# A one-hot matrix by node: compared on VectorE from broadcast destinations instead of transposed on TensorE

**Profile.** How to read it: one execution, slowest core, us unless ns; L and a number is a source line. 1 busy time by engine, 2 the same in 40 slices (tenths; PEclk the granted TensorE clock), 3 DMA queues, 4 the chain that set the end, 5 groups by cost and what they waited for, 6 DMA issues and landing times. The chain is left out here.

```text
span 4239.1 us, 86378 instructions
## 1 busy us (share of the span) xinstructions
PE 3897.9 (92%) x26074; PEld 3222.7 (76%) x26075; DVE 2530.0 (60%) x7426; ACT 1710.9 (40%) x3000; POOL 2201.4 (52%) x2105
## 2 busy tenths in 40 slices
PE   7849999999999999999999999958999998689998
PEld 3428888888888888888888888836666666467776
DVE  8946766766766766766776776655555555212222
ACT  1114444444444444444444444425445545322222
POOL 5647666666666666666666666601111121234443
PEclk9969999999999999999999999978888888789999
DMA  8944444444444444444444444524344334255554
GB/s 254 289 146 115 110 112 107 110 111 108 110 112 107 111 111 108 110 111 108 110 111 108 110 111 108 104 85 138 130 139 146 130 131 138 73 157 164 164 166 131
DMA packets 376949, 540.63 MB, mean 128 GB/s; under 512 B 103834, under 2 KB 280243, under 8 KB 376733
## 3 DMA queue, kind: packets, MB, share of 16 engines
q0 software_dynamic: 101376, 296.04, 25.4%
q1 hardware_dynamic: 275517, 243.92, 18.9%
HBM read 387.92 MB, written 154.71 MB: 128 GB/s over the span
## 5 line engine op out<-in xcount | busy, mean ns | idle before, releaser
L317 POOL DMA_INDIRECT xl<-xl_d,idx x1584 | 1673.3, 1056 | 785.6 <-issue 443.6
L468 ACT ACTIVATE s<-psz 128x512 f32<-128x512 f32 x792 | 473.4, 598 | 1133.0 <-PE psz L537 1133.0
L555 PE MATMUL psa<-px,hot 128*128 128x264 f32 x3168 | 838.6, 401 | 5.2 <-DVE px L443 5.2
L548 PEld LDWEIGHTS pss<-att_sb,s 128*128 128x128 f32 x6336 | 772.6, 192 | 11.7 <-ACT s L468 1.1
L548 PE MATMUL pss<-att_sb,s 128*128 128x8 f32 x6336 | 763.5, 247 | 0.7 <-ACT s L468 0.7
L555 PEld LDWEIGHTS psa<-px,hot 128*128 128x128 f32 x3168 | 563.9, 191 | 75.2 <-DVE px L443 5.3
L535 PE MATMUL psz<-hotT,xrp 128*128 128x512 f32 x1584 | 583.6, 449 | 26.2 <-ACT hotT L459 16.2
L537 PEld LDWEIGHTS psz<-ident,xl 128*128 128x128 f32 x3168 | 396.8, 141 | 108.7 <-issue 1.4
L537 PE MATMUL psz<-ident,xl 128*128 128x128 f32 x3168 | 477.0, 273 | 0.0
L443 DVE TENSOR_TENSOR px<-xl,px 128x1536 f32<-128x1536 f32 x264 | 451.5, 1751 | 1.3 <-ACT px L493 1.3
L1480 PE MATMUL x_psy<-wd,x_hT 128*128 x1680 | 400.2, 381 | 0.1
(11 more groups left out here) (232 smaller groups left out, 5266.2 us busy)
## 6 DMA issues: line engine op xcount, KB each, us to landing
H_d<-hrow SPq DMA_DIRECT2D x50, 1024.0 KB, 5.0
xl<-xl_d,idx POOLq DMA_INDIRECT x1584, 3.2
st<-st_d SPq DMA_DIRECT2D x132, 136.0 KB, 2.2
st_d<-new SPq DMA_DIRECT2D x132, 136.0 KB, 1.9
xrw<-xr_d SPq DMA_DIRECT2D x132, 132.0 KB
n_st<-st_d SPq DMA_DIRECT2D x25, 544.0 KB, 6.1
x_row<-routed_d SPq DMA_DIRECT2D x105, 129.0 KB, 2.5
xl_d<-lr SPq DMA_DIRECT2D x25, 528.0 KB
```

What stands on the lines that cost most here:

```text
L317: pool.indirect_dma_start(xl[:, r, j, :], None, xl_d[:, :], bass.IndirectOffsetOnAxis(idx[:, r, j:j + 1], 0)).then_inc(xl_in[r][j // 4], 16)
L468: act.activation(s[:, h, 512 * g:512 * g + 512], psz[:, h, :], ACT.Relu, scale=0.8).then_inc(s_made, 1)
L548: last = pe.matmul(ps_e[:, HEADS * j:HEADS * j + HEADS], s[:, h, P * j:P * j + P], att_sb[:, h, :], start=h == 0, stop=h == 1)
L555: last = pe.matmul(psa[:, 0:HEADS * HS], hot[:, qc, j, :].bitcast(F32), px[:, qc, j, :, :].rearrange("p h f -> p (h f)"), start=j == 0, st ...
```

**Old kernel.**

- time, median of 3 runs: 4240.19 us (4239.15 to 4245.81)
- the profiled execution: 4241.19 us, span 4239.1 us
- busy from 1500 to 2000 us, in the edge stage: TensorE 494.46 us, VectorE 346.65 us, ScalarE 230.76 us, GpSimd 340.78 us of 500 us
- TensorE's granted clock there: 1.00
- DMA there: 0.41 of the 16 engines, 110 GB/s

**Reference program.**

```python
x_l = (x @ Wl + bl).reshape(N, HEADS, OUT_DIM)
x_r = (x @ Wr + br).reshape(N, HEADS, OUT_DIM)
s = jax.nn.leaky_relu(x_l[src] + x_r[dst], NEG_SLOPE)
e = jnp.einsum('ehd,hd->eh', s, att)
m = jax.ops.segment_max(e, dst, num_segments=N)
p = jnp.exp(e - m[dst])
denom = jax.ops.segment_sum(p, dst, num_segments=N)
alpha = p / denom[dst]
out = jax.ops.segment_sum(alpha[:, :, None] * x_l[src], dst, num_segments=N)
```

**Modification.** Each block's destinations are loaded a second time, as one row of 1,536 numbers broadcast to all 128 partitions (`dstb`). VectorE adds the partition's number to `base` (`basep`) and compares `dstb` with it, three times 512 columns, reading with a stride of 12 elements; that writes `hotT` directly. It does so ahead of `hot`. The transposes, their PSUM tile and ScalarE's copy to `hotT` are gone; `hotTb` is copied from `hotT` in SBUF.

```diff
             def load_window(k, r, extra):
                 sp.dma_start(dsti[:, r, :], ...).then_inc(win_in[r], 16)
+                sp.dma_start(dstb[:, r, :], dstv[one(which(k, extra)), :, :].rearrange("o p j -> o (p j)").to_broadcast([P, BLOCK])).then_inc(win_in[r], 16)
...
             def make_hot(k, r, u):
-                dve.wait_ge(win_in[r], 48 * (u + 1))
+                dve.wait_ge(win_in[r], 64 * (u + 1))
...
                 dve.tensor_scalar(rel[:, r, :], dsti[:, r, :], base[:, r, 0:1], None, ALU.subtract).then_inc(rel_made, 1)
+                dve.tensor_tensor(basep[:, r, :], base[:, r, :], pid[:], ALU.add).then_inc(basep_made, 1)
...
                 dve.tensor_tensor(xrp[:, r, 1, :], xrw[:, r, 0:D], xrp[:, r, 0, :], ALU.subtract).then_inc(xrp_made, 1)
+                dve.wait_ge(basep_made, k + 1)
+                if not (isinstance(k, int) and k < 3):
+                    dve.wait_ge(otb_copied, 3 * (k - 2))
+                for g in range(G):
+                    dve.tensor_scalar(hotT[:, r, 512 * g:512 * g + 512].rearrange("p (j e) -> p j e", j=4), dstb[:, r, :].rearrange("p (e j) -> p j e", j=C)[:, 4 * g:4 * g + 4, :],
+                                      basep[:, r, 0:1], None, ALU.is_equal).then_inc(hott_made, 1)
...
         def _(act):
-            def copy_hotT(k, r, u):
-                for g in range(G):
-                    act.wait_ge(ot_tr, 3 * k + g + 1)
-                    if not (isinstance(k, int) and k < 3):
-                        act.wait_ge(z_made, 6 * (k - 2))
-                    act.copy(hotT[:, r, 512 * g:512 * g + 512], psot[:, g, :]).then_inc(ot_copied, 1)
...
                     for g in range(G):
-                        act.copy(hotTb[:, r, 512 * g:512 * g + 512], psot[:, g, :]).then_inc(otb_copied, 1)
+                        act.wait_ge(hott_made, 3 * k + g + 1)
+                        act.copy(hotTb[:, r, 512 * g:512 * g + 512], hotT[:, r, 512 * g:512 * g + 512].bitcast(F32)).then_inc(otb_copied, 1)
...
         def _(pe):
-            def turn_hot(k, r, u):
-                for g in range(G):
-                    pe.wait_ge(hot_made, 3 * k + g + 1)
-                    if not (isinstance(k, int) and k == 0):
-                        pe.wait_ge(otb_copied, 3 * (k - 1) + g + 1)
-                    for c_ in range(4):
-                        last = pe.transpose(psot[:, g, P * c_:P * c_ + P], hot[:, r, 4 * g + c_, :], identr[:])
-                    last.then_inc(ot_tr, 1)
...
                 def z(g, h):
                     if h == 0:
-                        pe.wait_ge(ot_copied, 3 * k + g + 1)
+                        pe.wait_ge(hott_made, 3 * k + g + 1)
```

More of the change, by code:

```diff
@@ L165, in edges @@
         ring = lambda n: [sem(f"{n}{r}") for r in range(RING)]
-        idx = sb("idx", [P, RING, C], I32); dsti = sb("dsti", [P, RING, C], I32); base = sb("base", [P, RING, 1])
+        idx = sb("idx", [P, RING, C], I32); dsti = sb("dsti", [P, RING, C], I32); dstb = sb("dstb", [P, RING, BLOCK], I32); basep = sb("basep", [P, RING, 1]); pid = sb("e_pid", [P, 1]); base = sb("base", [P, RING, 1])
         xrw = sb("xrw", [P, RING, XW]); xrp = sb("xrp", [P, RING, 2, D], F32R); xl = sb("xl", [P, RING, C, XW]); px = sb("px", [P, RING, C, HEADS, HS])
@@ L180, in edges @@
         t2 = sb("t2", [P, HEADS * HS]); ones_and_zeros = sb("ones_and_zeros", [P, C, 3])
-        ident = sb("ident2", [P, P]); identr = sb("identr", [P, P], F32R); ones = sb("ones2", [P, P]); iota = sb("iota2", [P, P])
+        ident = sb("ident2", [P, P]); ones = sb("ones2", [P, P]); iota = sb("iota2", [P, P])
         tab = sb("tab", [1, 2, BLOCKS + EXTRA + 1], I32)
-        psz = ps("psz", [P, 2, 512]); psot = ps("psot", [P, G, 512], F32R); pss = ps("pss", [P, 512]); psv = ps("psv", [P, 512]); psa = ps("psa", [P, 512])
+        psz = ps("psz", [P, 2, 512]); pss = ps("pss", [P, 512]); psv = ps("psv", [P, 512]); psa = ps("psa", [P, 512])
         ps_e = pss[:, 0:96]
@@ L190, in edges @@
         consts = sem("consts2"); cz = sem("cz2"); oz = sem("oz"); attin = sem("attin")
-        hot_made = sem("hot_made"); ot_tr = sem("ot_tr"); ot_copied = sem("ot_copied"); z_made = sem("z_made"); s_made = sem("s_made"); e_made = sem("e_made"); e_copied = sem("e_copied")
+        hot_made = sem("hot_made"); hott_made = sem("hott_made"); basep_made = sem("basep_made"); z_made = sem("z_made"); s_made = sem("s_made"); e_made = sem("e_made"); e_copied = sem("e_copied")
         rel_made = sem("rel_made"); xh_made = sem("xh_made"); xrp_made = sem("xrp_made")
@@ L196, in edges, with nothing @@
         block = ctx.enter_context(nc.Block())
+        def nothing(k, r, u):
+            pass
         def pipeline(eng, slot, first_hot, k0, n):
@@ L270, in slot @@
                             settle()
-                            sp.wait_ge(rel_made, 2 * k)
+                            sp.wait_ge(hott_made, 3 * k)
                             settle()
@@ L306, in _ @@
             pool.iota(iota[:], [[1, P]], base=0, channel_multiplier=0, allow_small_or_imprecise_dtypes=True).then_inc(consts, 1)
+            pool.iota(pid[:], [[0, 1]], base=0, channel_multiplier=1, allow_small_or_imprecise_dtypes=True).then_inc(consts, 1)
             def gathers(k, r, u, free=True):
@@ L340, in _ @@
             dve.wait_ge(cz, 2)
-            dve.tensor_copy(identr[:], ident[:]).then_inc(consts, 1)
             dve.wait_ge(consts, 4)
             def make_hot(k, r, u):
-                dve.wait_ge(win_in[r], 48 * (u + 1))
+                dve.wait_ge(win_in[r], 64 * (u + 1))
                 if not (isinstance(k, int) and k < 3):
@@ L495, in slot @@
                     leaky(2, 1)
-                if a and ahead:
-                    copy_hotT(k + 1, (r + 1) % RING, u + 1 if r == 2 else u)
             act.wait_ge(consts, 4)
-            pipeline(act, slot, copy_hotT, 0, BLOCKS)
+            pipeline(act, slot, nothing, 0, BLOCKS)
             act.wait_ge(attin, 16 * 10)
@@ L502, in _ @@
             with act.If(more > 0):
-                pipeline(act, slot, copy_hotT, BLOCKS, EXTRA)
+                pipeline(act, slot, nothing, BLOCKS, EXTRA)
         @block.tensor
@@ L608, in slot @@
                     scores(k, 1, 1)
-                if a and ahead:
-                    turn_hot(k + 1, (r + 1) % RING, u + 1 if r == 2 else u)
-            pipeline(pe, slot, turn_hot, 0, BLOCKS)
+            pipeline(pe, slot, nothing, 0, BLOCKS)
             more = pe.value_load(tab[0:1, 1, BLOCKS + EXTRA:BLOCKS + EXTRA + 1], min_val=0, max_val=EXTRA)
             with pe.If(more > 0):
-                pipeline(pe, slot, turn_hot, BLOCKS, EXTRA)
+                pipeline(pe, slot, nothing, BLOCKS, EXTRA)
 def project(nc, passed, x, Wl, Wr, bl, br, att, xn_d, xl_d, xr_d, st_d):
```

**Outcome.** The edit cost 15.9% of the run time.

The changed kernel takes 4914.84 us (median of 4 runs, 4913.37 to 4917.53), the kernel before 4239.67 us beside it: a ratio of 1.1592, 95% interval 1.1572 to 1.1613. It is 675 us slower, 5.1 us in each of the 132 blocks. The profiled execution took 4914.0 us, its span is 4912.2 us.

The account below looks back on a forecast made before the run. VectorE and TensorE were taken to bound each block together, VectorE's wait being closest to the limit. Each block grows by 1.0 us, 132 of them by about 130 us, giving 4370 us, range 4290 to 4450 us.

Parts of the forecast that it names:

- Three compares of 1.9 us and an addition of 0.16 us.: On VectorE, ahead of hot and px: the new compares and small addition put 2.06 us more before px ends.
- TensorE can come to its sums 1.3 us earlier, px ends 2.06 us later, so the sums start about 1.05 us later than before.: At TensorE's wait for px: px ends at 1518.50, sums start at 1518.6 instead of 1517.52; a block grows by 1.0 us.
- What follows the sums keeps its length, because it is TensorE's work and VectorE's in turn.: After the sums in each block: transposed scores, scan and way back to px were claimed to keep their length.
- The copy that ScalarE loses had slack, and the added load lies two blocks ahead.: ScalarE's removed copy and the added load of destinations: neither was given a term in the block's 1.0 us.
- The way to "not slower": On VectorE: compares at 0.3 us per 512 columns fit 1.08 us of slack, about 4240 us; faster 0.07, same 0.04.

**Why the prediction was wrong: the wait it forecast halved TensorE's clock.**

The forecast was 4370 us, 4290 to 4450; the measured time is 4914.84 us. The direction was right, and so was the delay that it named: VectorE finishes its products px later, and TensorE's sums wait for them. The size was not, because this delay is the smaller part of the cost.

**Main cause.** The compares stand ahead of px on VectorE and delay it by 1.85 us, and TensorE, which has lost its transposes, waits 2.1 us for it in every block; before, it did not wait for px. Behind that wait its granted clock is 0.50 in place of 1.00 for 9.1 us, on average, of each block of 23.8 us. Of the 675 us, about 550 us are this clock and about 125 us the late px itself. A run in which TensorE does twenty-four transposes that nobody reads during the wait, and all else stays, shows it: clock 1.00, 4353.35 us, a ratio to the kernel before of 1.0294 in place of 1.1592. That time lies in the range of the forecast, which was thus right for the late px alone.

**"Three compares of 1.9 us and an addition of 0.16 us."** This was the time added on VectorE. Right: the trace shows 1.85 us and 0.15 us.

**"TensorE can come to its sums 1.3 us earlier, px ends 2.06 us later, so the sums start about 1.05 us later than before."** Right, with each size a little too large. Counted from the start of `dm`, VectorE's last step of the weights, in one block before and one after, TensorE comes to its sums 1.20 us earlier (6.39 us in place of 7.59), px ends 1.85 us later (8.36 in place of 6.51), and the sums start 0.83 us later (8.42 in place of 7.59). With the clock held up by the unread transposes a block takes 19.58 us (VectorE's `lastmax` starts at 325.1 us for the first and 2889.5 us for the last of 132 blocks), against 18.69 us before, by the same two starts (324.9 and 2773.8): 0.89 us more, and the forecast for this sum was 1.0 us, 4370 us in all.

**"What follows the sums keeps its length, because it is TensorE's work and VectorE's in turn."** This is the step that failed. From the start of the sums to the start of `dm`, the same instructions took 11.02 us before (1517.52 to 1528.54) and take 15.98 us in one block after (1804.97 to 1820.95), 15.4 us on average over 105 blocks. With the unread transposes in the wait, and so at full clock, they take 11.03 us. The lines, two of before and two of after:

```profile
1517.52 1.14 PE L555 MATMUL psa<-px,hot 128*128 128x264 f32 x4
...
1528.54 0.21 DVE L432 TENSOR_SCALAR dm<-d 128x96 f32<-128x96 f32 x1
```

```profile
1804.97 1.15 PE L547 MATMUL psa<-px,hot 128*128 128x264 f32 x4 [2.12 <-DVE px L454]
...
1820.95 0.21 DVE L443 TENSOR_SCALAR dm<-d 128x96 f32<-128x96 f32 x1
```

Durations read at a clock of 1.00 were carried over to a slot in which TensorE first stands still for 2 us; the sum priced that wait by its length alone. The trace of before held a warning: the edge stage ran at 1.00 with TensorE busy 494 of 500 us, while the last stages, where it is busy 1323 of 1539 us, ran at 0.88 (the third number from the end of this row):

```profile
2700.00:4239.00 1539.00, 1323.15 (x6678) 1005.63 (x6676) 643.22 (x2140) 573.41 (x894) 405.31 (x412) 0.88 0.43 134
```

The Trainium skill, page "TensorE: Matmul & The Clock Gate", Part 1, says that the throttled state is the default and that "activity releases the throttle", with 1.2 and 2.4 GHz as the two levels; the granted clocks here agree, 0.50 and 1.00 and almost nothing between in stretches of one microsecond.

**"The copy that ScalarE loses had slack, and the added load lies two blocks ahead."** Right for the load, which lands in 4.0 us. The copy had less slack than this says: in the trace of before, TensorE's first matmul on `hotT` waited 0.17 us for it in the block read, which the sum counts within its 1.3 us. With the three compares moved to a place where VectorE waits for TensorE anyway, and with the load and all else of the change kept, the kernel took 4126.67 us, 0.9726 of the kernel before. So the cost lies in the place that the change gave the compares, not in the compares or the load.

**The way to "not slower"** that the prediction named, compares of 0.3 us each, did not happen: one takes 0.68 us by the mean of its group. What makes the change a gain, in the run just named, is their place in the queue and not their speed.

**Still open:** what decides, block by block, whether a shorter wait takes the clock. With one compare left ahead of px, TensorE waits 0.6 to 1.0 us, and 33 of 93 blocks lose the clock; the kernel took 4336.43 us. Even with all three compares at the early place, 11 of 100 blocks lose it, behind waits of 0.24 to 0.42 us, while most blocks with such waits keep it.

**What to carry to other kernels.**

Where a change makes a TensorE that hardly idled wait inside each pass of a loop, its matmul durations may not be carried over: look at the granted clock in short stretches, and price the matmuls behind the wait at half clock as a second case. Work that is added to a queue goes where its engine already waits for another engine, and not ahead of the result that the bounding engine needs next: the same three compares cost 675 us at the one place and brought 116 us at the other. Idle time that cannot be taken out can be filled on TensorE with matmuls that nobody reads; here this gave back about 550 us when they filled the whole wait, and about 430 us when they left some 1.1 us of it.

**What the runs showed of the hardware that was not expected.**

- A wait of 2.0 to 2.1 us on TensorE, in a stage where it was otherwise busy without a break, took the granted clock to 0.50 in 105 of 105 blocks, and the clock came back only after 9.1 us on average of work at half speed (10.2 us in 71 of the blocks, 6.8 us in 34).
- Shorter waits did so in a share of the blocks: 30 of 87 with waits of 1.0 to 1.2 us behind twelve unread transposes, 33 of 93 with waits of 0.6 to 1.0 us, 11 of 100 with waits of at most 0.42 us, none of 92 with waits of at most 0.21 us behind twenty-four unread transposes.
- The compares on VectorE, which read int32 at a stride of 12 elements, took 676 ns for 512 columns, about as long as the compare of two tensors of the same size (687 ns).
